# Graph attention with residual and layer norm: a new order of the start-up work on TensorE, VectorE, ScalarE and the load queues

### What does this kernel compute?

```python
# x: (8192, 128) f32, adj: (8192, 8192) f32 of zeros and ones, W: (128, 128), a: (256,)
Wh = x @ W
e = leaky_relu((Wh @ a[:128])[:, None] + (Wh @ a[128:])[None, :], 0.2)
mask = (adj > 0) | eye(8192)
alpha = softmax(where(mask, e, -9e15), axis=1)
out = layernorm(x + alpha @ Wh, axis=-1)
```

### Which lines change?

Twenty more transposes of the identity run on TensorE before the first x is transposed (32 for 12). ScalarE's queue loads `a` and W ahead of its piece of x, and takes over two pieces of x from SyncE's queue; its loads of `adj` slots 0 to 3 stand at other places. The product for the row of scores (`s_ps`) goes behind the transpose that spreads the maximum, and what VectorE makes of it goes from step 0 to step 2. The last projection step (`HELD`, step 15) leaves the loop and runs among the first numerators; two numerators, not three, are built inside the loop, each between `keep_scores` and `take_projection` and no longer behind both. ScalarE starts the pieces of the first mask one step later and takes mask 1 ahead of the last exponentials. The copy of the first group's sums stands ahead of mask 11 and no longer behind it, and TensorE turns them at tile 12 of the next group, not at tile 8.

```diff
-    EARLY = 3
+    EARLY = 2
+    HELD = NX - 1
...
+        def scalar_loads_x(u, b):
+            return b == 2 or b == 1 and SHIFT // 2 <= u < SHIFT
...
-                    if not pool_loads_x(u, b):
+                    if not pool_loads_x(u, b) and not scalar_loads_x(u, b):
                         load_x(nc.sync, u, b, x_in[u])
...
         def _(act):
-            load_x(nc.scalar, 0, 2, x_in[0])
-            act.dma_start(w_sb[:, :], w_dram).then_inc(w_in, 16)
             act.dma_start(a_row.rearrange("p k d -> p (k d)"), a_dram.unsqueeze(0).broadcast_to([P, 2 * D])
                           ).then_inc(a_in, 16)
+            act.dma_start(w_sb[:, :], w_dram).then_inc(w_in, 16)
+            load_x(nc.scalar, 0, 2, x_in[0])
...
-                load_x(nc.scalar, u, 2, x_in[u])
-            for b in range(2, Q):
-                load_adj(nc.scalar, 0, b)
+                for b in (1, 2):
+                    if scalar_loads_x(u, b):
+                        load_x(nc.scalar, u, b, x_in[u])
...
             copy_x(1)
+            load_next(0)
             copy_x(2)
-            for t in range(NX):
+            for t in range(HELD):
                 raise_scores(t)
...
-                if t == 1:
+                if t == 3:
                     act.wait_ge(row_ready, 1)
...
-                elif t == 3 or t == 4:
-                    load_next(1, range(t - 1, t))
+                elif t == 5 or t == 8:
+                    load_next(1, range(2, 3) if t == 5 else range(3, Q))
                 elif t == 7:
                     raise_q(0, NX // 2)
-                elif t == 8 or t == 9:
-                    load_next(2, range(t - 6, t - 5))
-                if 9 <= t < 9 + LU * PIECES:
-                    first_mask((t - 9) // PIECES, (t - 9) % PIECES)
-                elif t == 13 or t == 14:
-                    load_next(3, range(t - 11, t - 10))
+                elif t == 11 or t == 13:
+                    load_next(2, range(2, 3) if t == 11 else range(3, Q))
+                if 10 <= t < 10 + LU * PIECES:
+                    first_mask((t - 10) // PIECES, (t - 10) % PIECES)
+            mask(1)
+            load_next(3)
+            raise_scores(HELD)
             raise_q(NX // 2, NX // 2)
+            load_next(4)
...
-            for m in range(1, MASKS):
+            for m in range(2, MASKS):
+                g, c = m // NC, m % NC
+                if m == NC + 3:
+
+                    take_sums(0)
                 mask(m)
                 load_next(m + AR - 1)
-                g, c = m // NC, m % NC
...
-                elif g > 0 and c == 3:
+                elif g > 1 and c == 3:
                     take_sums(g - 1)
...
             take_projection(0)
-            dve.wait_ge(shift_ready, 1)
-            dve.wait_ge(s_psum, 1)
-            nc.vector.tensor_scalar(rho[:, 0, :], s_ps, top[:, :], 0.0, ALU.add, ALU.max).then_inc(row_ready, 1)
-            for t in range(1, NX):
+            for t in range(1, HELD):
                 keep_scores(t)
+                if t == HELD - EARLY - 1:
+                    transpose_mask(0)
+                elif t >= HELD - EARLY:
+                    numerators(t - (HELD - EARLY))
                 take_projection(t)
-                if t == NX - EARLY - 1:
-                    transpose_mask(0)
-                elif t >= NX - EARLY:
-                    numerators(t - (NX - EARLY))
+                if t == 2:
+                    dve.wait_ge(shift_ready, 1)
+                    dve.wait_ge(s_psum, 1)
+                    nc.vector.tensor_scalar(rho[:, 0, :], s_ps, top[:, :], 0.0, ALU.add, ALU.max).then_inc(row_ready, 1)
...
+                if g == 0 and t == 3:
+                    keep_scores(HELD)
+                elif g == 0 and t == 9:
+                    take_projection(HELD)
...
-            idle_turns(12)
+            idle_turns(32)
             transpose_x(0)
             transpose_x(1)
             pe.wait_ge(wext_ready, 3)
             project_x(0)
-
-            nc.tensor.matmul(s_ps, w_ext[:, D:D + 1].broadcast_to([P, P]), xt[0],
-                             start=True, stop=True).then_inc(s_psum, 1)
             transpose_x(2)
             pe.wait_ge(tmaxp_ready, 1)
             nc.tensor.transpose(tmax_ps, tmax_p[:, :].broadcast_to([P, P]), ident[:, :]).then_inc(tmax_spread, 1)
-            for t in range(1, NX):
+
+            nc.tensor.matmul(s_ps, w_ext[:, D:D + 1].broadcast_to([P, P]), xt[0],
+                             start=True, stop=True).then_inc(s_psum, 1)
+            for t in range(1, HELD):
                 project_x(t)
...
-                if n == 26:
+                if n == 0:
+                    project_x(HELD)
+                elif n == 26:
...
-                elif n // RT > 0 and n % RT == 8:
+                elif n // RT > 0 and n % RT == (12 if n // RT == 1 else 8):
                     turn_sums(n // RT - 1)
```

More of the change, by code:

```diff
@@ L437, in copy_x @@
                 nc.scalar.copy(xt[t % XT], tr[t % TR]).then_inc(xt_ready, 1)
[L439 to L447, removed]
             def raise_scores(t):
@@ L734, in _ @@
                 g, t = n // RT, n % RT
-                if g == 0 and t == 10:
+                if g == 0 and t == 3:
+                    keep_scores(HELD)
+                elif g == 0 and t == 9:
+                    take_projection(HELD)
+                elif g == 0 and t == 10:
                     scores_of_rows()
```

### What does the profiler show before the change?

How to read it: one execution, slowest core, us unless ns; L and a number is a source line. 1 busy time by engine, 2 the same in 40 slices (tenths; PEclk the granted TensorE clock), 3 DMA queues, 4 the chain that set the end, 5 groups by cost and what they waited for, 6 DMA issues and landing times.

```text
span 937.4 us, 8084 instructions
## 1 busy us (share of the span) xinstructions
PE 918.1 (98%) x2449; PEld 446.7 (48%) x2449; DVE 896.4 (96%) x1556; ACT 511.9 (55%) x265; POOL 45.8 (5%) x94
## 2 busy tenths in 40 slices
PE   7899999999999999999999999999999999999996
PEld 6644444444444444444444444444444444444785
DVE  3799999999999999999999999999999999999995
ACT  3755575654728455473854637375472746546350
POOL 3000000000000000000000000000000000000000
PEclk8999999999999999999999999999999999999999
DMA  9999999999999999999999999999999999999800
GB/s 272 306 345 347 346 342 347 297 348 284 336 329 286 347 260 352 286 319 345 270 348 266 352 302 313 347 267 348 264 347 314 301 345 273 346 276 337 279 12 14
DMA packets 276417, 281.60 MB, mean 300 GB/s; under 512 B 10080, under 2 KB 272736, under 8 KB 276368
## 3 DMA queue, kind: packets, MB, share of 16 engines
q1 hardware_dynamic: 136496, 136.14, 50.3%
q10 hardware_dynamic: 136192, 135.55, 49.9%
q0 software_dynamic: 3680, 9.34, 2.9%
HBM read 276.76 MB, written 4.23 MB: 300 GB/s over the span
## 4 chain that ended last, share of the span: by engine, by line
PE 89%; DMA 6%; ACT 2%; DVE 1%; issue 1%; ACTq 0%; SPq 0%; DVEq 0%
PE acc L914 81%; DMA adj_sb<-in_adj_dram 5%; PE acc L923 3%; PE proj L923 3%; ACT mask_sb L421 1%; PE turned L939 1%; DMA x_sb<-in_x_dram 1%; PE proj L882 1%; PE proj L874 0%; PE turned L882 0%; ACTq L299 0%; ACT whv L454 0%; PE acc L893 0%; DVE whv L639 0%; DVE pt L626 0%
## 5 line engine op out<-in xcount | busy, mean ns | idle before, releaser
L914 PE MATMUL acc<-pt,whv 128*128 128x512 f32 x1920 | 828.0, 593 | 2.1 <-DVE pt L626 2.1
L626 DVE SCALAR_TENSOR_TENSOR pt<-rho,q,mask_t 128x512 f32<-128x512 f32 x1024 | 695.7, 744 | 8.9 <-PE acc L914 7.7
L914 PEld LDWEIGHTS acc<-pt,whv 128*128 128x128 f32 x1920 | 363.8, 190 | 454.7 <-issue 357.0
L421 ACT ACTIVATE mask_sb<-adj_sb 128x4096 uint8<-128x4096 int32 x127 | 455.9, 3610 | 113.8 <-DMA adj_sb<-in_adj_dram 108.3
L595 DVE STREAM_TRANSPOSE mask_t<-mask_sb 128x1024 uint32<-128x1024 uint32 x127 | 157.6, 1241 | 0.0
L504 ACT ACTIVATE std<-mv,eps_sb 128x4 f32<-128x4 f32 (+1 forms) x17 | 5.0, 297 | 184.5 <-DVE mv L713 184.5
L384 POOL DMA_DIRECT2D out_dram<-o_sb x60 | 29.6, 500 | 517.0 <-ACT o_sb L512 517.0
L490 ACT COPY ht<-acc 128x512 f32<-128x512 f32 x15 | 8.8, 585 | 57.6 <-PE acc L914 55.5
L923 PE MATMUL proj<-pt,whv 128*128 128x256 f32 x128 | 37.1, 379 | 0.0
L923 PE MATMUL acc<-pt,whv 128*128 128x256 f32 x128 | 37.0, 380 | 0.0
L512 ACT ACTIVATE o_sb<-y,shift,rstd 128x128 f32<-128x128 f32 x61 | 25.2, 482 | 20.0 <-DVE shift L723 20.0
(11 more groups left out here) (78 smaller groups left out, 120.3 us busy)
## 6 DMA issues: line engine op xcount, KB each, us to landing
adj_sb<-in_adj_dram ACTq DMA_DIRECT2D x256, 512.0 KB, 15.0
adj_sb<-in_adj_dram SPq DMA_DIRECT2D x256, 512.0 KB, 13.5
rho<-rho_dram POOLq DMA_DIRECT2D x15, 256.0 KB, 6.2
out_dram<-o_sb POOLq DMA_DIRECT2D x60, 64.0 KB, 5.3
x_sb<-in_x_dram SPq DMA_DIRECT2D x13, 128.0 KB, 8.9
x_sb<-in_x_dram POOLq DMA_DIRECT2D x11, 128.0 KB, 8.7
x_sb<-in_x_dram ACTq DMA_DIRECT2D x8, 128.0 KB, 9.2
out_dram<-o_sb SPq DMA_DIRECT2D x6, 32.0 KB, 1.7
```

Source lines behind the costliest of these rows:

```text
L421: nc.scalar.activation(words, bits, ACT.Relu, scale=MASK_SCALE).then_inc(mask_ready, 1)
L626: nc.vector.scalar_tensor_tensor(out=pt[:, n % PR, :], in0=rho[:, g % 2, :], scalar=q[:, t:t + 1], in1=mask_bytes[w // LU % MT + w % LU * ...
L914: nc.tensor.matmul(acc[g % 2][:, :], whv[:, t, 0:D], pt[:, n % PR, :], start=t == 0, stop=t == RT - 1).then_inc(pt_used, 1)
```

### How fast was the old version?

| what | before |
|---|---|
| measured time, median of 3 | 938.94 us (938.19 to 949.38) |
| profiled execution, own time | 939.27 us |
| its span | 937.4 us |
| TensorE (PE) busy | 918.1 us, 98% |
| VectorE (DVE) busy | 896.4 us, 96% |
| ScalarE (ACT) busy | 511.9 us, 55% |
| DMA | 281.60 MB, mean 300 GB/s |
| chain that ended last | PE 89%, DMA 6%, ACT 2%, DVE 1% |

### What happened to the run time?

Change in run time: +5.7%.

The changed kernel took 998.44 us (988.93 to 1005.17, four executions) where the kernel before took 939.11 us (938.19 to 949.38, four): 1.0572 times as long, with a 95% interval of 1.0456 to 1.0688. 933.0 us had been forecast, with a range of 929.5 to 937.5 us. Single executions of one kernel differ by up to several per cent, and the ratios leave the most disturbed ones out, so that a ratio isn't always that of the two medians.

The account below looks back on a forecast made before the run. The prediction took VectorE as the limit up to about 51 us and TensorE, without a gap, after about 106 us. Gains of 4.2 and 2.1 us less 0.3 us gave 6.0 us, so 933.0 us, range 929.5 to 937.5 us.

Parts of the forecast that it names:

- a side term: Loads of `adj` for slot 3, asked for about 3 us earlier: only 0.3 us taken off the gain.
- step 0 ran at half speed: Start-up projection: eight matmuls took 2.10 us against 1.06 us later; 32 turns of the identity should give full speed.
- the bound of the exponentials would come 3.6 us earlier: Start-up, ahead of the first exponential: full speed, the moved row product and earlier `a` bring the bound about 3.6 us forward.
- the numerators 4.2 us: After the start-up: VectorE's stream of numerators should start about 4.2 us earlier, with three waits of 0.37 us hidden.
- The three terms given for the bound: Start-up: half speed about 2.7 us, row product moved behind the maximum's spread about 0.8 us, earlier `a` some 0.3 us.
- the stop of 2.1 us ahead of the first turned sums: TensorE waits 2.1 us once for the copy that stood behind a mask; all of it is gained.
- the sum be 6.0 us: Whole kernel: 4.2 us from the numerators plus 2.1 us from the turned sums less 0.3 us for loads.
- after 106 us TensorE runs without a gap: From about 106 us on: the end moves only by what the start-up and first turned sums give.
- the loads take back 0.3 us: Mask 3, slack 3.0 us against a 4.2 us gain: slot 3 asked for about 3 us earlier, so only 0.3 us lost.
- The rival, 941 us: Start-up: moved loads meet a full DMA, each step waits some 0.4 us more; no chance of its own given.

### Why was the prediction wrong?

The main cause of the loss is a limit that the prediction took for a side term: the loads of `adj`. In the changed kernel what DMA moves falls from 320 GB/s at 500 to 550 us to 242 GB/s at 850 to 900 us while it stays fully busy, and 55.1 us are lost behind 599 us. With it the landings of one slot spread (2 MB of `adj` in four pieces, of which each of the 16 DMA engines reports its part, so 64 landings): the time from the first to the last of them grows from 9.7 us (median of slots 32 to 63) to 22.4 us (slots 96 to 119), where it went from 6.3 to 8.8 us before. Two runs show that pauses in the loads prevent this. With one wait a group added to the changed kernel, until all slots that ScalarE had asked for had landed, it took 944.98 us, 1.0064 times the kernel before (1.0037 to 1.0091), where the change without it took 1.0572 times, and that spread stayed at 6.5 us. With nothing but ScalarE's wait for the variances put one mask later in the kernel before, it took 1008.13 us, 1.0601 times (1.0548 to 1.0654): from 110 to 350 us, the time in which one of the two queues was without work had gone from 8% to 0%, and the rate fell later on, to 247 GB/s. In the changed kernel this share was 2%. Each share and each spread is that of one traced execution.

Point by point:

- *That step 0 ran at half speed, and that longer turns of the identity would mend it*: right. The eight matmuls took 1.13 us for 2.10 us, at a granted clock of 1.00 (2.4 GHz) from 5 us on, where it had been 0.50 (1.2 GHz) between 10 and 15 us after 3.2 us without work.
- *That the bound of the exponentials would come 3.6 us earlier, and the numerators 4.2 us*: right in kind, too large. (The three terms given for the bound, 2.7, 0.8 and 0.3 us, add up to 3.8 us.) The first exponential came 2.36 us earlier, as the turns ended only at 8.0 us and the second x held TensorE for 0.73 us. The first numerator came 3.5 us earlier.
- *That the stop of 2.1 us ahead of the first turned sums would be gained in full, and the sum be 6.0 us*: nearly, up to 544 us. VectorE was 3.3 us ahead at mask 3, the stop of 2.1 us was gone, and TensorE was 5.33 us ahead from 156 to 544 us. With the loads of the start in their old order, one execution of four took 931.61 us.
- *That after 106 us TensorE runs without a gap, so that the end moves only by what the start gives*: this step failed. TensorE ran without a gap up to 599 us; behind that it stood for data that came late, and 55.1 us were lost. The forecast took it that the loads would keep their rate, whatever the start did, and gave no margin for them. In the kernel before VectorE was 96% busy and DMA was at work throughout, at a share of 1.08 to 1.10 of its engines in each 100 us from 100 to 800 us.
- *That the loads take back 0.3 us, since slot 3 is asked for 3 us earlier*: the request was misread and the term priced the wrong thing. ScalarE's two pieces of the slot were asked for 1.0 and 2.1 us earlier, SyncE's two at about the same time as before (25.74 and 28.66 us, for 25.28 and 28.73), and mask 3 could start 0.4 us earlier. Its slack fell from 3.0 to 0.1 us. That cost nothing yet: in groups 3 to 8 the masks were again finished 9.4 to 11.2 us ahead of their transposes (before 12.2 to 12.6 us). What the loads took back was no delay at the start but the fall of their rate behind 544 us. ScalarE stood at the variances for 137.8 us in all, before for 184.5 us, and only some 10 us of that difference lie ahead of 544 us; the rest goes with the late slots.
- *The rival, 941 us, by moved loads that deliver x and `adj` later in the start-up*: the right engine, the wrong place and size. With the new order of the loads alone in the kernel before, it took 964.66 us, 1.0184 times (1.0013 to 1.0355).

Which part of the change brings the fall on stays open. With the loads of the start put back, 981.24 us were measured (931.61 to 993.32). With the copy and the turns of the first group's sums put back, it took 942.77 us (1.0014 times, 0.9956 to 1.0072), but that also gave back the early start. With TensorE held back by 40 needless turns of the identity (4.53 us) it took 960.15 us (1.0207 times, 1.0122 to 1.0293), though TensorE was then 0.8 us behind the kernel before from the third group on, so that TensorE is ahead isn't the whole of it. The kernel before itself slows in some executions (up to 975.00 us among 13).

That the 16 DMA engines come apart from each other fits the spread of the landings: in slots 32 to 63 of the changed kernel it is already wider (9.7 for 6.3 us) while the two queues are only 0.7 us apart. Later a lag of one queue adds to it (6.1 us in slots 96 to 119). Why such engines would move less was not shown. It matters where they write, as far as the runs go: one queue alone, filling one half of the partitions, moves 207 GB/s, both queues filling both halves 347 GB/s, and with the quadrants dealt out so that both queues often write the same half the kernel took 1176.89 us at 239 to 255 GB/s. That engines which have drifted apart clash in the same way is an inference. The Trainium skill, in "SBUF — State Buffer", section "Door 1: The DMA port swizzle", says that partitions 0 to 63 are reached through 8 of 16 ports, and so are partitions 64 to 127, and puts a port at 27.2 GB/s; by that, one half would take at most 218 GB/s, an estimate from that page, and the 207 GB/s of the trace agree. The section "Can I just issue two DMAs to hit both halves?" of the same page puts the gain of two transfers at once, at partitions 0 and 64, at 6%. Here the measurement differs, 347 against 207 GB/s, and it decides.

What first makes the landings spread was not shown either.

### What carries over to other kernels?

Where a kernel's loads are at work for the whole of it, an earlier start of the compute engines is no safe gain: ask what the loads' rate rests on. Busy shares don't tell, and here the lead of the masks over their transposes didn't either, for nine groups. What told was the spread of a load's landings from group to group, the GB/s of late stretches beside that of early ones, and a single kernel whose executions differ by several per cent. A wait that idles a queue can be worth keeping; before it is removed or moved, look at these. In this kernel two queues that fill the same tile did best when they filled different halves of the partitions at the same time.

### What did the runs show of the hardware that was not expected?

- With two load queues that hardly ever ran dry, the landings of a slot spread over hundreds of microseconds, and the common rate of the 16 DMA engines fell by a quarter (320 to 242 GB/s) at an almost unchanged busy share of 1.10 to 1.12. Of the page of the profile only the GB/s row tells it. The extremes of issue to landing, between 700 and 800 us, in the kernel before, the changed one, and the changed one with a pause:

```profile
DMA to landing us min/median/max: 6.9/13.4/20.0
```

```profile
DMA to landing us min/median/max: 9.9/13.8/25.8
```

```profile
DMA to landing us min/median/max: 5.0/15.3/17.6
```

- The median hardly moves between the first two; the slowest piece does, from 20.0 to 25.8 us, and a slot is ready only with its last piece.
- A wait that was added made a kernel 53 us shorter (998.44 to 944.98 us; 1.0572 to 1.0064 times the kernel before), and a wait moved by one mask made another 6% longer (1.0601 times).
- One queue that fills 64 partitions moved 207 GB/s, two that fill 128 moved 347 GB/s.
